# Filler matmuls on TensorE, expert weights loaded in another order, and a mask written by TensorE for two tiles

## The diff under test

Seven places of TensorE's program get filler matmuls (`idle(n)`: n bf16 matmuls of 128x128 by 512 columns into a bank whose values nobody reads then). Each expert's gate and up weights are loaded for all eight experts when the first layer ends, then the down weights of seven; only the eighth's down weights come at the end. For that the buffers that live in the causal part leave the space of experts 5 and 6 (and all but the down part of expert 7): to a new tensor `causal`, to `late` and to `v_all`. For the last two tiles TensorE writes the mask ahead of the second scores, four matmuls from `mask_kq`, and GpSimd's two selects are left out.

```diff
-        def load_expert(e):
+        def load_gate_up(e):
...
+        def load_down(e):
...
         sp.wait_ge(s["c_acc"], B)
-        for e in range(5):
-            load_expert(e)
+        for e in range(E):
+            load_gate_up(e)
+        for e in range(E - 1):
+            load_down(e)
...
         sp.wait_ge(s["e_lgs"], B)
         sp.wait_ge(s["h_upd"], B)
-        sp.wait_ge(s["e_xout0"], 8 * B)
-        sp.wait_ge(s["e_xout1"], 8 * B)
-        for e in range(5, 8):
-            load_expert(e)
+        load_down(E - 1)
...
-            if r is not None:
+            if r is not None and r < B - 2:
                 for f in range(2):
                     half = EX1[:, f].rearrange("p j (g q) -> p (j g) q", g=2)
                     pool.wait_ge(s["h_exp"], 2 * r + f + 1)
...
+        def idle(n):
+
+            for _ in range(n):
+                masked(b7, mask_qk)
+
...
-            if u is not None:
-                pe.wait_ge(s["h_sel"], 2 * u + 2)
+            if i == B + 2:
+                idle(9)
+            if u is not None:
+                if u < B - 2:
+                    pe.wait_ge(s["h_sel"], 2 * u + 2)
+                else:
+                    pe.wait_ge(s["h_exp"], 2 * u + 2)
                 pe.wait_ge(s["d_rot"], 3 * min(i, B))
...
                 scores(qT[r % 2], kT[r % 2], HD, False, "h_S1")
+            if i in (B, B + 1):
+                idle(4)
+            if i == B + 2:
+                idle(5)
...
                 heads_T(b7, pad[r % 2][:, 0], "h_QM")
+                if r >= B - 2:
+                    for j in range(4):
+                        masked(PS[:, j, :], mask_kq)
+            if i == B + 2:
+                idle(4)
...
                 transpose(b5, o_sb, KD, "h_oT")
+            if i == B + 3:
+                idle(13)
...
-                scores(kT[r % 2], qT[r % 2], HD + 1, True, "h_S2")
+                scores(kT[r % 2], qT[r % 2], HD + 1, r < B - 2, "h_S2")
...
+        idle(8)
         pe.wait_ge(s["e_lgs"], B)
         pe.wait_ge(s["r_dve"], 6)
...
         ins.then_inc(s["r_pe"], 1)
 
+        idle(32)
         pe.wait_ge(s["r_hots"], 3)
...
+        pe.wait_ge(s["r_tables"], 1)
+        idle(16)
         pe.wait_ge(s["experts_in"], 16 * 4 * E)
-        pe.wait_ge(s["r_tables"], 1)
         skewed(pe, step_f, NJ, 5)
...
-                    if not due(r):
-                        act.wait_ge(s["c_acc"], B)
```

More of the change, by code:

```diff
@@ L109, in program @@
     mask_qk = sb("mask_qk", [P, P], BF16)
+    mask_kq = sb("mask_kq", [P, P], BF16)
     before = sb("before", [P, P], BF16)
@@ L128, in program @@
     t01 = v_all[:, 0:2 * D].rearrange("p (a d) -> p a d", a=2)
-    first = {0: 0, 2: 0, 5: 0}
+    first = {0: 0, 2: 0, 5: 0, 7: GU}
     def carve(e0, shape, parts=P):
@@ L136, in carve, with split @@
         first[e0] = at + n
-        count = 3 if e0 else 2
+        count = {0: 2, 2: 3, 5: 2, 7: 1}[e0]
         assert first[e0] <= count * WE, first
-        flat = W[:, e0:e0 + count, :].rearrange("p e w -> p (e w)")[0:parts, at:at + n]
+        return split(W[:, e0:e0 + count, :].rearrange("p e w -> p (e w)")[0:parts, at:at + n], shape)
+    def split(flat, shape):
         if len(shape) == 2:
@@ L173, in program, with keep @@
     b_g = carve(2, (E,))
-    w_qk1 = carve(5, (KD, 2 * D))
-    w_v1 = carve(5, (KD, D))
-    w_o1 = carve(5, (KD, D))
+    w_o1 = carve(7, (KD, D))
+    o_sb = carve(7, (D,))
+    oT = carve(7, (KD, P))
+    eT = [carve(7, (KD, P)), carve(5, (KD, P))]
+    causal = sb("causal", [P, KD * 3 * D + 2 * HD + 5 * D])
+    kept = [0]
+    def keep(shape, flat=causal):
+        n = int(np.prod(shape))
+        lo, kept[0] = kept[0], kept[0] + n
+        return split(flat[:, lo:lo + n], shape)
+    w_qk1 = keep((KD, 2 * D))
+    w_v1 = keep((KD, D))
+    cosb = keep((HD,))
+    sinb = keep((HD,))
+    xn = [keep((D,)) for _ in range(2)]
+    xT = [keep((KD, P)) for _ in range(2)]
+    en = [keep((D,)), late[:, 6 * D:7 * D]]
+    rot_a = late[:, 0:2 * D].rearrange("p (h d) -> p h d", d=HD)
+    rot_b = late[:, 2 * D:4 * D].rearrange("p (h d) -> p h d", d=HD)
+    ots = late[:, 4 * D:4 * D + 4 * P]
+    EX1 = v_all[:, 0:H * P].rearrange("p (f j n) -> p f j n", f=2, j=4)
+    vaug = [v_all[:, H * P + 2 * D * u:H * P + 2 * D * (u + 1)].rearrange("p (h c) -> p h c", h=H) for u in range(4)]
     pos_t = carve(5, (D,))
@@ L184, in program @@
     b_o = carve(2, (D,))
-    cosb = carve(5, (HD,))
-    sinb = carve(5, (HD,))
     typ = carve(5, (B,))
@@ L189, in program @@
     n0 = carve(5, (D,))
[L190 to L201, removed]
     uT = [carve(5, (KD, P)) for _ in range(2)]
@@ L212, in program @@
     glog = carve(5, (E,))
-    es = PT.rearrange("p h t -> p (h t)").rearrange("p (e d) -> p e d", e=E)
+    es = carve(5, (E, D))
     es_sum = es[:, 4:6, :]
-    en = [carve(5, (D,)) for _ in range(2)]
-    eT = [carve(5, (KD, P)) for _ in range(2)]
     free = [0]
@@ L312, in program @@
     o_heads = over_heads(o_sb)
-    EX1 = PT.rearrange("p h t -> p (h t)").rearrange("p (f j n) -> p f j n", f=2, j=4)
     EX = EX0.rearrange("p (f j n) -> p f j n", f=2, j=4)
@@ L488, in step_ab @@
                 pool.memset(mask_qk[:], 0.0).then_inc(s["p_set"], 1)
+                pool.memset(mask_kq[:], 0.0).then_inc(s["p_set"], 1)
                 pool.memset(before[:], 1.0).then_inc(s["p_set"], 1)
@@ L491, in step_ab @@
             if i == 9:
-                pool.wait_ge(s["p_set"], 10)
+                pool.wait_ge(s["p_set"], 11)
                 for k in range(2):
@@ L499, in step_ab @@
                                    pattern=[[-1, P]], channel_multiplier=1).then_inc(s["masks"], 1)
+                pool.affine_select(out=mask_kq[:], in_=mask_kq[:], compare_op=ALU.is_ge, fill=NEG, base=0,
+                                   pattern=[[1, P]], channel_multiplier=-1).then_inc(s["masks"], 1)
                 pool.affine_select(out=before[:], in_=before[:], compare_op=ALU.is_gt, fill=0.0, base=0,
@@ L868, in _ @@
             step_ab(i)
-        pe.wait_ge(s["masks"], 8)
+        pe.wait_ge(s["masks"], 9)
         pe.wait_ge(s["ident_b"], 1)
@@ L1135, in _ @@
             step_ab(i)
-        act.wait_ge(s["masks"], 8)
+        act.wait_ge(s["masks"], 9)
         xn_T_out(0)
```

## The computation

```python
q = _rope_embed(q)
k = _rope_embed(k)
scores = jnp.einsum('bhqd,bhkd->bhqk', q, k) / jnp.sqrt(jnp.asarray(Dh, x.dtype))
scores = scores + causal
attn = jax.nn.softmax(scores, axis=-1)
out = jnp.einsum('bhqk,bhkd->bhqd', attn, v)
...
routing_indices = jnp.argmax(router_logits, axis=-1)
for e in range(E):
    mask = (routing_indices == e)[..., None]
    xe = jnp.where(mask, hidden_states, 0.0)
    g = jnp.einsum('sbh,ih->sbi', xe, gate_w[e])
    u = jnp.einsum('sbh,ih->sbi', xe, up_w[e])
    ye = jnp.einsum('sbi,hi->sbh', jax.nn.silu(g) * u, down_w[e])
    out = out + jnp.where(mask, ye, 0.0)
```

## Where the time went without the edit

| what | value |
|---|---|
| time, median of 3 runs | 785.98 us (783.92 to 786.02) |
| the profiled execution's own time, its span | 792.01 us, 790.3 us |
| TensorE busy, mean granted clock | 692.1 us (88%), 0.932 |
| VectorE busy | 418.3 us (53%) |
| GpSimd busy | 349.2 us (44%) |
| ScalarE busy | 268.2 us (34%) |
| chain of waits: TensorE, VectorE, ScalarE, GpSimd, DMA | 69%, 10%, 6%, 6%, 3% |
| first layer ends, first load of expert weights | about 365 us |
| last five steps of the causal part | about 513 to 558 us |
| routing tables and the wait for weights | 558 to 582.6 us |
| the expert groups | 582.6 us to the end |

### Profiler output for the unedited kernel

How to read it: one execution, slowest core, us unless ns; L and a number is a source line. 1 busy time by engine, 2 the same in 40 slices (tenths; PEclk the granted TensorE clock), 3 DMA queues, 4 the chain that set the end, 5 groups by cost and what they waited for, 6 DMA issues and landing times.

```text
span 790.3 us, 16400 instructions
## 1 busy us (share of the span) xinstructions
PE 692.1 (88%) x5850; PEld 482.6 (61%) x5851; DVE 418.3 (53%) x910; ACT 268.2 (34%) x573; POOL 349.2 (44%) x593
## 2 busy tenths in 40 slices
PE   2777999999999999977899999987249999999992
PEld 1655666666666556533677777775127777777772
DVE  4766587878886665525577777643602222222220
ACT  1324444444444333421556555552001111111110
POOL 5863555666544443233444444431032444444431
PEclk9878999999999999989999999975569999999997
DMA  7500000000000000004940000000741111111110
GB/s 207 172 15 8 9 8 10 9 1 2 2 2 1 2 2 2 2 1 138 315 125 29 28 29 29 28 15 27 242 128 34 41 42 51 41 46 53 31 40 8
DMA packets 28052, 39.07 MB, mean 49 GB/s; under 512 B 5645, under 2 KB 21134, under 8 KB 27984
## 3 DMA queue, kind: packets, MB, share of 16 engines
q1 hardware_dynamic: 23904, 27.92, 11.7%
q0 software_dynamic: 4080, 10.23, 4.5%
HBM read 31.72 MB, written 7.21 MB: 49 GB/s over the span
## 4 chain that ended last, share of the span: by engine, by line
PE 69%; DVE 10%; ACT 6%; POOL 6%; issue 4%; DMA 3%; SPq 2%; DVEq 0%; POOLq 0%; ACTq 0%
PE PS L605 23%; PE PS L904 14%; PE PS L919 8%; PE PS L780 5%; PE PS L599 4%; POOL W L528 4%; DVE W L1312 4%; PE PS L801 2%; PE PS L731 2%; PE PS L660 2%; DMA W<-in_downT 2%; ACT W L1095 2%; PE PS L935 2%; DVE W L1203 2%; ACT W L956 2%
## 5 line engine op out<-in xcount | busy, mean ns | idle before, releaser
L605 PE MATMUL PS<-W 128*128 128x256 f32 (+3 forms) x968 | 295.5, 448 | 28.4 <-DMA W<-in_L_attn_wvT 12.0
L605 PEld LDWEIGHTS PS<-W 128*128 128x128 f32 x968 | 162.0, 206 | 104.4 <-issue 53.8
L956 ACT ACTIVATE W<-PS 128x256 f32<-128x256 f32 (+3 forms) x226 | 84.6, 398 | 176.1 <-PE PS L599 73.0
L904 PE MATMUL PS<-W,late 128*128 x368 | 118.1, 465 | 1.8 <-DVE late L1527 1.8
L904 PEld LDWEIGHTS PS<-W,late 128*128 128x128 f32 x368 | 68.9, 193 | 33.7 <-issue 3.7
L599 PE MATMUL PS<-ident,W 128*128 128x128 f32 x288 | 51.9, 298 | 12.1 <-DVE W L1183 9.4
L435 POOL TENSOR_TENSOR rs<-rs,neghalf 128x1 f32<-128x1 f32 x96 | 57.2, 596 | 8.0
L558 POOL DMA_INDIRECT out<-v_all,si x23 | 23.2, 1010 | 81.4 <-DVE v_all L1504 81.4
L599 PEld LDWEIGHTS PS<-ident,W 128*128 128x128 f32 x288 | 36.2, 151 | 33.3 <-issue 17.6
L522 POOL TENSOR_TENSOR pad<-W 128x256 f32<-128x256 f32 x32 | 22.6, 726 | 72.5 <-DVE W L1390 72.5
L1519 DVE TENSOR_TENSOR v_all<-PS,v_all 128x704 f32<-128x704 f32 x23 | 20.5, 892 | 59.1 <-PE PS L904 59.1
(11 more groups left out here) (164 smaller groups left out, 1079.2 us busy)
## 6 DMA issues: line engine op xcount, KB each, us to landing
W<-in_gateT SPq DMA_DIRECT2D x8, 704.0 KB, 11.8
W<-in_upT SPq DMA_DIRECT2D x8, 704.0 KB, 10.9
W<-in_downT SPq DMA_DIRECT2D x8, 448.0 KB, 13.2
W<-in_L_ffn_We SPq DMA_DIRECT2D x8, 256.0 KB, 6.4
W<-in_downT SPq DMA_DIRECT2D x8, 256.0 KB, 11.3
xn_rows<-W SPq DMA_DIRECT2D x16, 128.0 KB, 1.7
h_rows<-h SPq DMA_DIRECT2D x16, 128.0 KB, 1.8
W<-W SPq DMA_DIRECT2D x64, 2.0 KB
```

Of the source, the lines that this page charges most:

```text
L605: ins = pe.matmul(dst, a, b, start=n == 0, stop=n == len(lhsT) - 1)
L904: ins = pe.matmul(PS[:, 1 + 2 * half + n, 0:IH], xsT[u][:, k, :], w, start=k == 0, stop=k == KD - 1)
L956: act.activation(dst, src, ACT.Copy, **k).then_inc(s[sem], 1)
```

## Timing with the edit

The edit saved 0.68% of the run time.

| what | before | changed |
|---|---|---|
| time, median of 20 runs each | 787.46 us (783.92 to 793.87) | 784.22 us (781.25 to 788.88) |
| ratio on the same chip, 95% interval | 1 | 0.9932 (0.9911 to 0.9953) |
| profiled execution, its span | 792.01 us, 790.3 us | 781.88 us, 780.2 us |
| TensorE's mean granted clock | 0.932 | 0.963 |

The kernel became 0.7% faster by the ratio on the same chip, some 5.4 us of 787.46. The medians differ by only 3.2 us, but the one of before says little by itself: its 20 runs lie in two groups, 11 from 783.92 to 787.54 us and 9 from 791.27 to 793.87 us. Ratios further down are to runs of the kernel before that were taken beside the experiments (medians 791.96 us, and 792.16 us for the last one), so ratios are to be compared and not times.

A forecast was written before the change was run, and what follows sets the result against it. TensorE was taken as nearly always busy in the causal part, then slowed by gaps, half clock and late expert loads. 786 - 15 (gains) + 8 (stall) = 779 us, range 769 to 788 us.

The forecast's parts named there:

- The stall: Causal part, third tile: VectorE waits for the first tile's store, landing about 422 us; stalls some 7 us, counted 8.
- The end of the causal part: Fillers in TensorE's gaps hold the clock: 4 us up to the last tile's second scores, 5 us in steps behind.
- The mask: Last tiles: TensorE's mask takes selects, 2.15 us, off the chain, but nine fillers nearly fill that time; about nothing.
- My way to slower: Fillers at half speed on the path (4 us), stall costs 12 us, weights gain only 8: 794 us; slower 0.14.
- Routing: Routing after the causal part: its matmuls give 1 us.
- The weights: After routing: first transposes wait for gathered rows, 5.5 us earlier; full clock in first gate and up, 2 us.
- The sum: Whole kernel: gains add to 17.5 us, counted as 15 since the clock may hold only in part.

The follow-up runs named there:

- the last one: Changed kernel without its filler matmuls and with the last two tiles' selects back on GpSimd: 790.95 us, ratio 1.0025 to the kernel before.

## Review

### Why the prediction was right in its size, and where a step missed

The main cause of the outcome: fillers or mask matmuls in the causal part's last steps (7.4 us), the weights that no longer hold up the first transposes (5.9 us) and a fuller clock behind them (1.8 us) save 15.1 us in the traces, and the loads in one block take 8.7 us of that back, since a row store waits behind them. Two numbers show it. With the seven down loads spread over seven tiles, and nothing else altered, the ratio to the kernel before went from 0.9932 to 0.9814, and the stretch from the first load to the maxima of tile 14 (tiles are counted from 0, so the last but one) from 163.3 to 153.1 us. With fillers and mask matmuls both taken out, the ratio was 1.0025, and the stretch from those maxima to the last router logits 37.6 us instead of 30.0.

- The stall. I forecast that the first tile's row store would wait behind 16.6 MB of loads in SyncE's queue until about 422 us, and that VectorE would stand 7 us at the third tile, 8 us with the clock. It landed at 416.0 us in a span that was 3.7 us early; VectorE stood 6.46 us, the clock was half until about 428 us, and the stretch grew by 8.7 us. The wait came nearly as forecast, but the slow clock behind it was mis-sized: the step with the stall grew by 6.0 us and the next one by 4.2 us, where I had 1 us for the clock. That the total still came close to 8 us is luck: the new order also removed 1.5 us that the old one cost in the second and third step, which I had not counted. The mechanism was read from the trace of before alone: when the old load ended, at what rate, and when the buffer is wanted next. The Trainium skill, in "DMA: Bandwidth & Descriptors", under "Queues, rings and completion order", says that on each DMA engine the descriptors of a ring are consumed in ring order. The trace agrees: the store issued at 406.09 us behind the loads took 9.9 us to land, where the median of these stores is 1.7 us.
- The end of the causal part. I forecast 9 us from fillers that keep the clock full; from the maxima of tile 14 to the last router logits it was 7.4 us (37.4 to 30.0), and the clock was full from 520 us to about 568 us.
- The mask. I forecast that TensorE's mask brings about nothing. Beside the fillers that holds: with the selects back on GpSimd the ratio was 0.9929 against 0.9932. But one step missed: I hung the whole gain of these steps on the fillers. Without any filler, and with the mask left on TensorE, that stretch still took 30.2 us; without both, 37.6 us. The four mask matmuls run right behind the gap in which TensorE waits for the maxima. The clock fell to half in that gap (1.83 us), but it was full again within 5 us of the gap's end, where the kernel before needed about 10 us, and in the next such gap it stayed full. The mask also takes the last select, 2.15 us, off the chain; how much of the 7.5 us is clock and how much select, no run separates. My way to slower rested on the fillers alone too: with none at all, the kernel was still at 0.9963.
- Routing. I forecast 1 us; it was 0.5 us. The chain there is VectorE's, and only two short groups of matmuls are on it.
- The weights. I forecast that the first transposes come 5.5 us earlier and that a full clock in the first gate and up gives 2 us. The way from the index table to the first gate shrank by 5.9 us (11.9 to 6.1), and the first gate and up by 1.6 us (6.59 to 5.01), of which 1.3 us are left in the stretch to the end. One thing was other than I said: the transposes don't wait for the gathered rows but for the sixteen fillers ahead of them, which run at half clock for a part, 4.94 us on the chain. Without fillers they do wait for the rows; that way is then 0.5 us shorter, and the first gate and up 1.9 us longer.
- The sum. 17.5 us in parts, of which I counted 15; it was 15.1 us. That it met the 15 is partly luck, as the parts missed both ways: 7.4 us for 9 at the end of the causal part, 0.5 for 1 in routing, 5.9 for 5.5 and 1.3 for 2 at the weights; and the 2.5 us that I took off were for a clock that holds only in part, while it was full over the causal part's last steps. 786 - 15 + 8 gave 779 us against a measured 784.22 us. Of these 5.2 us, 1.5 lie in the level, since the median of the kernel before was 787.46 us and not 786. The other 3.8 us lie in the change, since the medians differ by 3.2 us instead of 7; but those runs of before fall in two groups, and the ratio on the same chip says 5.4 us, the traces from the first load on 6.4 us.

### What to carry to other kernels

A load that is moved early is not free because nobody waits for it: ask what is issued behind it in the same queue, and when that buffer is wanted again. The cure is often only the order: here the same bytes, sent in pieces behind the small stores, gave 9.0 us more from the first load to the end. Where one wants fillers to hold the clock across a gap, look first for useful work that can stand in the gap or right behind it; here each of the two sufficed for the last steps of the causal part and together they added nothing. And two remedies for one loss must be tested together as well as one by one: taking either away left that stretch as it was within 0.7 us, taking both away made it 7.6 us longer.

### What the runs showed of the hardware

- The down weights, whose rows in HBM are 1 KB long, came in at 233 to 236 GB/s with a DMA share of 1.12 to 1.13 (windows from 395 to 410 us of the changed kernel), the gate and up weights, with rows of 2.8 KB, at 397 to 410 GB/s with a share of 1.03 to 1.04 (windows from 365 to 390 us). Five experts with the two kinds mixed had come at 265 to 344 GB/s before (windows from 370 to 400 us). I had taken one rate for all.
- A gap of 1.83 us in TensorE's work behind the maxima (before, 520.9 to 522.7 us) is followed by a granted clock of 0.50 that lasts until about 532 us. Without fillers the clock fell at the same place, before 530 us, but with four mask matmuls (1.71 us) behind the first transposes after the gap it was full again by 534 us. In the next such gap of that kernel (1.84 us, up to 541.65 us) it didn't fall at all; why the two gaps differ stays open.
- The fillers ran back to back at 1.94 us for nine, 216 ns for 512 columns at 2.4 GHz. The Trainium skill, in "TensorE: Matmul & The Clock Gate", under "Wait — 56ns, not 53.3ns?", states 215.7 ns start to start for 512 columns at the full clock, and the trace agrees.
